# A gated delta-rule attention block with a ternary feed-forward on eight cores: diagonal blocks copied on ScalarE, and the gate product, the output sums and the last convolutions at other places of the step

## Chip, cores and metric

One Trainium2 chip, eight cores, each with its own two sequences of the batch of sixteen. The metric is the device time of the slowest core in microseconds (us). The engines are TensorE (PE), VectorE (DVE), ScalarE (ACT), GpSimd (POOL) and SyncE (SP), which issues the transfers.

## What is computed

```
xn = layernorm(x)                                   # x: 16 x 256 tokens x 256
q, k, v = silu(conv4(xn @ Wq)), ...                 # 16 heads of 128, causal 4-tap convolution per channel
g = exp(-softplus(xn @ Wfa @ Wfb + dt_bias) * exp(A_log)); beta = sigmoid(xn @ Wb)
q, k = l2norm(q) * 128**-0.5, l2norm(k)
for every token t:  S = S * g_t;  S += k_t (v_t - k_t S) beta_t;  o_t = q_t S
o = o * rsqrt(mean(o*o) + 1e-6) * norm_w * sigmoid(xn @ Wga @ Wgb)
out = x + o @ Wo + ffn(xn)                          # ffn: gated, weights rounded to three values
```

## The kernel before

A core has 512 tokens, two sequences of two chunks of 128 tokens. The scan over tokens is done chunk by chunk: products of decayed keys with keys and queries, built up by levels of block size 1, 2, 4, ... 128, then the inverse T of the triangular matrix I+L of each chunk, by the same doubling (blocks of 2, 4, 8, 16 and 32, and one joining of 64), then the solution U and the output.

The heads run through a software pipeline, `step(a, b, c, d, e, p)`, sixteen times. In one step five heads are at work: a = i builds its levels, b = i-1 inverts, d = i-2 solves and makes its output, c = i+1 gets its projections and convolutions, and e = i+2 has its weights split in a high and a low part. Every engine has a queue written by hand in this order, and nothing else orders the work: an instruction waits for semaphores (`now` for this head's value, `before` for that of the head before, `older` for two heads before), and whatever stands behind it on that engine waits too.

The parts that matter here, by their places in the step:

- PE (step at L587): for h in 2, 4, 8, 16, 32 it issues `inv_m` (L478; `inv_m32` L496), level h (L442; `level32` L450), a filler and `inv_t` (L489; `inv_t32` L506, L507). Fillers are halves of the projections of c (`three`, L374 to L376; the first half of k, "k0", stands behind the first `inv_m`), `solve_x` (L542), `solve_1` (L550), `output` (L558 to L560) at h = 8, and `gate2` (L570). Then follow `out_norms` of d (L576, sums of the squared output over the 128 rows), `inv_m64` (L515), `level64` (L459), `inv_t64` (L524), `level128` (L467), `solve_0` (L532), the four transpositions of V (L423), `key_norms` (L405), `diagonal` (L412), level 1 (L442), `spread` of d (L583, needs `rr_ok`), and `proj_g` of e. I call the stretch from `inv_m64` to k0 of the next step the tail.
- k0 waits for `wh_lo` (the last split of that head's weights on POOL, one step earlier) and for `cv3_v` (the last convolution of v on DVE, since both use one bank).
- ACT (step at L978): `out_sq` (L970, square of the output) stands behind the copy for h = 8; `gate2` (L964, tanh of the gate into `sg`, one buffer) and `key_squares` (L873) behind `inv_m64` (L916) and `level32`; then `inv_t64` (L922), tap v (L826) and the rest.
- DVE (step at L1288): `inv_t` (L1244, and transpositions of T at L1248; for h = 16 four transpositions of 32 rows at L1252 which put the diagonal blocks straight in `Tx`), `gate_out` (L1276, gate times output) behind the masks of h = 16, the last convolution of q (L1153) behind it; `inv_t32` (L1259, L1262), `masks32` (L1217); in the tail level 64, `out_norms` (L1281), `inv_first`, `first` (L1159, needs `lv128_mm`), the v convolutions (L1153), `norms` (L1170 to L1176), level 1 (L1189), `masks_0` and `scale_out` (L1286, needs `rb_mm`).
- POOL (step at L1589): `small_cols` (L1505) copies sixteen columns of per-channel constants of c; levels (L1518, L1526); `out_squares` (L1536, adds q squared to the squared output) behind level 16; in the tail level 64, `scales` (L1557, a power, needs `st_ok` of DVE), `split_queries` (L1562), level 1 of c, `scaled_masks` (L1549, needs `b2_ok` of DVE), `split_values` (L1562, signals `wh_lo`).
- SP reloads `wraw` for the next head but one as soon as `wh_lo` has come (L338).

```
397:             last = three(bnk, w0 + t, xh[:, t, :], xl[:, t, :], p, t == 0, t == KT - 1)
574:                 now(pe, u, "os_ok", "og_raw")
581:                 now(pe, u, "rr_ok")
1274:                now(ve, u, "osq_ok", "sg_ok")
1555:                now(gp, u, "st_ok")
```

Of the kernel before, what the change touches and what calls it, by code (L numbers as in the profile page):

```python
# [90 lines left out]
def build(nc, x_d, wh_d, wgb_d, sm_d, wfg_d, wb_d, wo_d, nw_d, wup_d, wgt_d, wdn_d, const_d, out_d):  # L91

    ctx = ExitStack()
    with ctx:  # L94
# [44 lines left out]
        def free_slots(h0, n):  # L139
# [16 lines left out]
        sm = sb("sm", [P, 16])  # L156
# [32 lines left out]
        sg = sb("sg", [P, TOK])  # L189
# [21 lines left out]
                    "ksq_ok", "kodd_ok", "v_norm", "tm_ok", "q32_ok", "q64_ok", "aq_ok", "ax_ok",  # L211
# [7 lines left out]
            "POOL": ["wf_lo", "wh_lo", "sm_ok", "g_sum", "os_ok", "kl2", "kl4", "kl8", "kl16", "kl32", "kl64", "kl128", "nh_ok",  # L219
# [148 lines left out]
        def _(pe):  # L368
# [150 lines left out]
            def inv_t64(u):  # L519

                constant_wait(pe)
                now(pe, u, "m64_ok", "s32_ok")
# [30 lines left out]
            def output(u, p):  # L553

                now(pe, u, "u1_ok", "q32_ok", "q64_ok", "aq_ok")
                for b in range(NB):
                    c0, c1 = 2 * b, 2 * b + 1
                    mm(bS[:, c0 * P:(c0 + 1) * P], U[:, c0, :], AQ[p][:, c0, :], start=True, stop=True)  # L558
                    mm(bS[:, c1 * P:(c1 + 1) * P], U[:, c0, :], AXc[p][:, b, P:2 * P], start=True, stop=False)
                    last = mm(bS[:, c1 * P:(c1 + 1) * P], U[:, c1, :], AQ[p][:, c1, :], start=False, stop=True)  # L560
                last.then_inc(S["o_mm"], 1)
# [25 lines left out]
            def step(a, b, c, d, e, p):  # L587
# [12 lines left out]
                for h in INVERSE:  # L600
# [12 lines left out]
                    if d and h == 8:  # L613
                        output(d, p)
# [19 lines left out]
                v_turn(a, b, c)  # L634
                if c:
                    key_norms(c)
# [142 lines left out]
            for h in INVERSE:  # L779
# [6 lines left out]
                if h == 8:  # L786
                    output(d, 0)
# [13 lines left out]
            output(b, 1)  # L801
# [8 lines left out]
        def _(act):  # L810
# [10 lines left out]
            def tap(u, n):  # L821

                i, c0 = {"k": (0, C_K), "q": (1, C_Q), "v": (2, C_V)}[n]
                now(act, u, "sm_ok", f"proj_{n}")
                before(act, u, f"silu_{n}")
                A(acc[:, i, :], conv_bank(u, i)[:, :], ACT.Copy, scale=sm[:, c0 + 3:c0 + 4]).then_inc(S[f"tap_{n}"], 1)  # L826

            def gate_parts(u):

                now(act, u, "sm_ok", "proj_g")  # L830
                A(grel[:, :], bG[:, :], ACT.Relu, bias=sm[:, C_DT:C_DT + 1])
                A(gbuf[:, :], bG[:, :], ACT.Abs, bias=sm[:, C_DT:C_DT + 1]).then_inc(S["g_read"], 1)
# [11 lines left out]
            def gate_out(u):  # L844

                now(act, u, "g_sum")
                before(act, u, "kq1", "kq2", "kl2")
                A(G[1][:, :], gbuf[:, :], ACT.Exp, scale=sm[:, C_A:C_A + 1]).then_inc(S["g_ready"], 1)
# [63 lines left out]

            def inv_m64(u):
# [46 lines left out]
            def gate2(u):  # L960

                now(act, u, "gg_mm")
                before(act, u, "og_raw")
                A(sg[:, :], bG[:, :], ACT.Tanh, scale=0.5).then_inc(S["sg_ok"], 1)  # L964
# [13 lines left out]
            def step(a, b, c, d, e, p):  # L978
# [12 lines left out]
                if d:  # L991
                    solve(d, p, 1)
                if c and a.h > 0:
                    gate_exp(c)
                    gate_ln(c)
                if e:
# [7 lines left out]
                if d:  # L1004
                    out_sq(d)
# [11 lines left out]
                if c:  # L1017
                    silu(c, "k")
                    silu(c, "q")
# [15 lines left out]
                if b:  # L1035
                    inv_t64(b)
                if c:
# [88 lines left out]
            for h in INVERSE:  # L1126
# [3 lines left out]
                if h == 8:  # L1130
                    out_sq(d)
                if h == 16:
                    gate2(b)
            half_chunks(b)
            inv_m64(b)
            inv_t64(b)
# [5 lines left out]
        def _(ve):  # L1142
# [4 lines left out]
            def conv(u, n, j):  # L1147
# [5 lines left out]
                STT(a, s, sm[:, c0 + 3 - j:c0 + 4 - j], a, ALU.mult, ALU.add).then_inc(S[f"cv{j}_{n}"], 1)  # L1153
# [76 lines left out]
            def inv_first(u, p):  # L1230

                now(ve, u, "ev1")
                before(ve, u, "t16_mm")
# [6 lines left out]
            def inv_t(u, h):  # L1240
# [6 lines left out]
                if h < 16:  # L1247
                    nc.vector.transpose(Tt[:, :, :], Tm[:, :, :]).then_inc(S[f"s{h}_ok"], 1)  # L1248
                else:
                    before(ve, u, "u1_mm")  # L1250
                    for _, _, r in quarters()[0:P // SB]:
                        last = nc.vector.transpose(Tx[r, :, r], Tm[r, :, :])  # L1252
                    last.then_inc(S["s16_ok"], 1)

            def inv_t32(u):

                now(ve, u, "t32_mm")
                before(ve, u, "m64_mm")
# [13 lines left out]
            def gate_out(u):  # L1272
# [3 lines left out]
                STT(OGr[:, :], sg[:, :], 1.0, bS[:, :], ALU.add, ALU.mult).then_inc(S["og_raw"], 1)  # L1276
# [11 lines left out]
            def step(a, b, c, d, e, p):  # L1288
# [4 lines left out]
                fill = {2: ("", "k1"), 4: ("k2", "k3"), 8: ("", "q1"), 16: ("q2", "q3"), 32: ("", "")}  # L1293
# [6 lines left out]
                for h in INVERSE:  # L1300
# [9 lines left out]
                    if h == 16 and d:  # L1310
# [411 lines left out]
```

## Time and profile before

| what | us |
|---|---|
| runs shown (3): lowest, median, highest | 545.85, 547.59, 547.69 |
| the profiled execution's own time | 545.38 |
| its span on the slowest core (core 2) | 543.6 |
| spans of the eight cores | 534.9 to 543.6 |
| mean granted clock of TensorE, by core | 0.915 to 0.939 of full speed |
| busy on core 2: PE, DVE, ACT, POOL | 466.8, 392.5, 337.0, 320.8 |

The profiled execution is within 0.5% of the median, and its time lies 1.8 us above the span of its slowest core. A busy PE is not PE at its peak, since matmuls overlap, and the others' busy times are shares of a pipeline in which they are often ahead.

### The profile page before, as it was taken

Reading aid. Unit: us, or ns where it says so; the run is one execution under the profiler, and the core shown is the slowest. Engines: PE = TensorE matmul, PEld = TensorE weight load, DVE = VectorE, ACT = ScalarE, POOL = GpSimd, SP = SyncE. Lnnn points to the kernel's source line nnn. Section 1 sums busy time; section 2 is a strip of 40 time slices with the busy share of each in tenths; the row PEclk is TensorE's granted clock in tenths of the full one; section 3 lists DMA queues with packets and bytes.
Section 4 is the critical chain, followed back from the end, with each engine's and each line's share of the span. In section 5 each row is a group of like instructions: output and inputs, shape, how many; then the busy total and the mean of one; then the engine's idle time right before and its main releaser. Section 6 shows DMA issues by size and latency. Waiting matters only on the chain. (4 is left out here: it accounts for less than half of the span.)

```text
span 543.6 us, 25885 instructions; the slowest of 8 cores (534.9 to 543.6 us)
## 1 busy us (share of the span) xinstructions
PE 466.8 (86%) x10834; PEld 355.1 (65%) x10834; DVE 392.5 (72%) x966; ACT 337.0 (62%) x765; POOL 320.8 (59%) x470
## 2 busy tenths in 40 slices
PE   2967678899888989798998998989888889799985
PEld 1556566666766766567776776667666667677764
DVE  4987786868778888787876678778989697835132
ACT  3355474667677777776766577767877767614210
POOL 3057575657576867685767567666767677444001
PEclk9978798779798989997979598979999999999999
DMA  8910001010000010100000010101010100000001
GB/s 243 295 40 2 1 2 35 9 37 8 23 23 17 30 36 9 38 8 28 19 23 16 8 38 8 37 7 40 7 37 10 37 8 5 7 4 8 2 1 40
DMA packets 6450, 16.96 MB, mean 31 GB/s; under 512 B 960, under 2 KB 3264, under 8 KB 5824
## 3 DMA queue, kind: packets, MB, share of 16 engines
q1 hardware_dynamic: 6336, 15.32, 9.0%
q8 instruction: 87, 1.43, 1.1%
q14 instruction: 27, 0.22, 0.1%
HBM read 14.79 MB, written 0.52 MB: 28 GB/s over the span
## 5 line engine op out<-in xcount | busy, mean ns | idle before, releaser
L1518 POOL TENSOR_TENSOR G<-G 128x256 f32<-128x256 f32 (+2 forms) x96 | 66.3, 691 | 82.6 <-PE bank L442 67.0
L1153 DVE SCALAR_TENSOR_TENSOR acc<-bank,sm,acc 128x510 f32<-128x510 f32 x144 | 106.3, 738 | 6.5 <-ACT acc L826 5.7
L1189 DVE TENSOR_TENSOR KQ<-KQ,G 128x512 f32<-128x512 f32 (+1 forms) x112 | 83.5, 745 | 35.5 <-PE bank L442 20.8
L1526 POOL TENSOR_TENSOR KL<-KL,G 128x256 f32<-128x256 f32 x96 | 65.8, 686 | 33.9 <-PE bank L459 33.9
L374 PE MATMUL bank<-xh,whi 128*128 128x512 f32 x96 | 48.5, 505 | 10.5 <-DVE acc L1153 9.7
L892 ACT ACTIVATE M<-bank 128x128 f32<-128x128 f32 x80 | 21.8, 272 | 52.0 <-PE bank L478 38.4
L1562 POOL TENSOR_TENSOR wlo<-wraw,whi 128x128 fp32r<-128x128 f32 (+1 forms) x64 | 48.9, 776 | 8.5 <-ACT whi L976 8.5
L1244 DVE TENSOR_TENSOR Tm<-bank,Tm 128x64 f32<-128x64 f32 x64 | 14.0, 219 | 40.4 <-PE bank L489 40.4
L957 ACT ACTIVATE U<-bank,b 128x128 f32<-128x128 f32 x64 | 20.0, 363 | 34.0 <-PE bank L550 22.2
L826 ACT ACTIVATE acc<-bank,sm 128x512 f32<-128x512 f32 x48 | 32.5, 677 | 11.1 <-issue 7.6
L375 PE MATMUL bank<-xl,whi 128*128 128x512 f32 x96 | 39.1, 407 | 0.0
L376 PE MATMUL bank<-xh,wlo 128*128 128x512 f32 x96 | 39.0, 407 | 0.0
L1549 POOL TENSOR_TENSOR mb<-cst,b2n 128x64 f32<-128x64 f32 x80 | 33.9, 438 | 8.5 <-DVE b2n L1176 8.5
L478 PEld LDWEIGHTS bank<-Tm,L 32*32 32x32 f32 x2048 | 22.2, 107 | 23.9 <-issue 23.9
L729 PE MATMUL bank<-wo,OG 128*128 128x256 f32 x128 | 35.7, 404 | 2.3 <-DVE acc L1153 1.5
L442 PE MATMUL bank<-KQ,KL 128*32 128x32 f32 x2048 | 31.1, 200 | 5.1 <-issue 4.9
L489 PE MATMUL bank<-M,Tt 32*32 32x32 f32 x2048 | 30.6, 195 | 5.6 <-issue 5.0
L1536 POOL TENSOR_TENSOR osq<-osq,qsq 128x512 f32<-128x512 f32 x16 | 20.2, 1264 | 23.8 <-ACT osq L970 23.8
L442 PEld LDWEIGHTS bank<-KQ,KL 128*32 128x32 f32 x2048 | 23.6, 113 | 15.2 <-issue 13.2
L489 PEld LDWEIGHTS bank<-M,Tt 32*32 32x32 f32 x2048 | 23.2, 108 | 14.3 <-issue 7.6
L1531 POOL TENSOR_TENSOR gbuf<-gbuf,grel 128x512 f32<-128x512 f32 x16 | 20.9, 1307 | 15.4 <-ACT gbuf L842 15.4
L374 PEld LDWEIGHTS bank<-xh,whi 128*128 128x128 f32 x96 | 18.7, 195 | 17.2 <-POOL wlo L1562 8.1
(165 smaller groups left out, 1277.3 us busy)
## 6 DMA issues: line engine op xcount, KB each, us to landing
wraw<-wh_dram SPq DMA_DIRECT2D x16, 448.0 KB, 3.3
wo<-wo_dram SPq DMA_DIRECT2D x1, 2048.0 KB, 19.5
slots<-wup_dram SPq DMA_DIRECT2D x1, 1024.0 KB, 9.8
slots<-wgt_dram SPq DMA_DIRECT2D x1, 1024.0 KB, 12.2
slots<-wdn_dram SPq DMA_DIRECT2D x1, 1024.0 KB, 14.7
wgb<-wgb_dram SPq DMA_DIRECT2D x16, 64.0 KB, 1.7
xt<-x_dram SPq DMA_DIRECT2D x1, 512.0 KB, 3.3
out_dram<-xt SPq DMA_DIRECT2D x2, 256.0 KB, 2.0
```

What stands on the lines that cost most here:

```text
L374: mm(bnk[:, :], whi[p][:, cols], hi, start=first, stop=False)
L375: mm(bnk[:, :], whi[p][:, cols], lo, start=False, stop=False)
L376: return mm(bnk[:, :], wlo[p][:, cols], hi, start=False, stop=last)
L442: last = mm(bnk[rows, c * SB:(c + 1) * SB].rearrange("p (k n h) -> p k n h", k=2, h=h), left[:, t0:t0 + SB], right, start=True, stop=True)
L489: last = mm(bT[rows, c * SB:(c + 1) * SB], Tt[rows, c, :], M[rows, c, :], start=True, stop=True)
L729: last = mm(out_cols(out_bank, c), OG[:, u.h, c * P:(c + 1) * P], wo[:, u.h, :], start=(u.h == 0 and c % 2 == 0), stop=(u.h == HEADS - 1 a ...
L1153: STT(a, s, sm[:, c0 + 3 - j:c0 + 4 - j], a, ALU.mult, ALU.add).then_inc(S[f"cv{j}_{n}"], 1)
L1189: TT2(o, o, g, ALU.mult).then_inc(S[f"kq{2 * h}"], 1)
L1518: GT(G[2 * h][:, :].unsqueeze(2), g2[:, :, 0, :], g2[:, :, 1, :], ALU.mult)
L1526: GT(o, s, g, ALU.mult).then_inc(S[f"kl{2 * h}"], 1)
L1549: last = GT(mb[:, n, :, :], const(K_SM + BHALF * n, BHALF).unsqueeze(1).to_broadcast([P, NC, BHALF]), b2n[:, :].unsqueeze(2).to_broadcast( ...
L1562: return GT(wlo[p][:, cols], wraw[:, cols], whi[p][:, cols].bitcast(F32), ALU.subtract)
```

## The change

`sg` and nothing else gets a second buffer; the copy of the constants on POOL goes, and its readers take the columns straight from `smalls`. For h = 16 DVE makes one transposition into `Tt`, as for the smaller blocks, and ScalarE copies the four diagonal blocks from it to `Tx` (`whole_chunks`); `inv_t32` on PE reads `Tt`. PE's `output` is issued one sequence at h = 8 and one at h = 16, `out_norms` takes halves of 64 columns where it took quarters of 32 and stands behind the transpositions of V, `key_norms` stands ahead of `inv_t64`, `spread` behind `proj_g`. On ACT `key_squares` goes ahead of `inv_m64`, silu of q behind `level32`, and tanh of the gate and the square of the output behind `inv_t64`. On DVE the last convolution of q goes behind the masks of h = 32, `gate_out` into the tail ahead of `first`, and the second convolution of v, the norms and the sums ahead of the third one. On POOL `out_squares` goes behind level 64, and `scales` and both remaining splits behind level 1 of c.

```diff
-        sm = sb("sm", [P, 16])
-        sg = sb("sg", [P, TOK])
+        sg = [sb(f"sg{p}", [P, TOK]) for p in range(2)]
...
             def inv_t32(u):
-                    whole = Tx[second_rows, c, second_rows]
+                    whole = Tt[second_rows, c, :]
...
             def inv_t64(u):
-                now(pe, u, "m64_ok", "s32_ok")
+                now(pe, u, "m64_ok", "s32_ok", "tx_ok")
...
             def out_norms(u):
-                for c, t0, rows in quarters():
-                    last = mm(bS[rows, c * H:c * H + SUMS], osq[:, t0:t0 + SB], const(K_OSC, SUMS), start=True, stop=True)
+                for c, t0, rows in chunk_halves():
+                    last = mm(bS[rows, c * H:c * H + SUMS], osq[:, t0:t0 + H], const(K_OSC, SUMS), start=True, stop=True)
...
# PE, step
-                    if d and h == 8:
-                        output(d, p)
+                    if d and h in (8, 16):
+                        output(d, p, h // 16)
...
-                if d:
-                    out_norms(d)
                 if b:
                     inv_m64(b, 1 - p)
                 if a:
                     level64(a)
+                if c:
+                    key_norms(c)
                 if b:
                     inv_t64(b)
...
                 v_turn(a, b, c)
+                if d:
+                    out_norms(d)
                 if c:
-                    key_norms(c)
                     diagonal(c)
...
-                if d:
-                    spread(d)
                 level_outputs(a.h, "u1")
                 if e:
                     proj_g(e, p)
+                if d:
+                    spread(d)
...
# ACT
+            def whole_chunks(u):
+                now(act, u, "s16_ok")
+                before(act, u, "u1_mm")
+                for _, _, r in quarters()[0:P // SB]:
+                    last = A(Tx[r, :, r], Tt[r, :, :], ACT.Copy)
+                last.then_inc(S["tx_ok"], 1)
...
-                if d:
-                    out_sq(d)
                 spare(a.h, 8)
...
                 if c:
                     silu(c, "k")
-                    silu(c, "q")
+                if b:
+                    whole_chunks(b)
+                if c:
+                    key_squares(c)
                 if b:
                     inv_m64(b)
                 level32(a, p)
-                if b:
-                    gate2(b)
+                spare(a.h, 32)
                 if c:
-                    key_squares(c)
-                spare(a.h, 32)
+                    silu(c, "q")
...
                 if b:
                     inv_t64(b)
+                    gate2(b)
+                if d:
+                    out_sq(d)
                 if c:
                     tap(c, "v")
...
# DVE
-                if h < 16:
-                    nc.vector.transpose(Tt[:, :, :], Tm[:, :, :]).then_inc(S[f"s{h}_ok"], 1)
-                else:
-                    before(ve, u, "u1_mm")
-                    for _, _, r in quarters()[0:P // SB]:
-                        last = nc.vector.transpose(Tx[r, :, r], Tm[r, :, :])
-                    last.then_inc(S["s16_ok"], 1)
+                nc.vector.transpose(Tt[:, :, :], Tm[:, :, :]).then_inc(S[f"s{h}_ok"], 1)
...
-                fill = {2: ("", "k1"), 4: ("k2", "k3"), 8: ("", "q1"), 16: ("q2", "q3"), 32: ("", "")}
+                fill = {2: ("", "k1"), 4: ("k2", "k3"), 8: ("", "q1"), 16: ("q2", ""), 32: ("", "q3")}
...
-                    if h == 16 and d:
-                        gate_out(d)
...
-                if d:
-                    out_norms(d)
                 spare(a.h, 64)
                 inv_first(a, p)
+                if d:
+                    gate_out(d)
                 if c:
                     first(c)
                     conv(c, "v", 1)
+                    conv(c, "v", 2)
+                    norms(c)
+                if d:
+                    out_norms(d)
                 if c:
-                    norms(c)
+                    conv(c, "v", 3)
                     up(c, 1)
-                    conv(c, "v", 2)
-                    conv(c, "v", 3)
                     masks_0(c)
...
# POOL
-                if c:
-                    small_cols(c)
...
-                if d:
-                    out_squares(d)
                 output_weights(a)
...
                 up(a, 64)
                 if d:
-                    scales(d)
-                if e:
-                    split_queries(p)
+                    out_squares(d)
                 spare(a.h, 64)
                 if c:
                     up(c, 1)
+                if d:
+                    scales(d)
+                if c:
                     scaled_masks(c, 0)
                 if e:
+                    split_queries(p)
                     split_values(e, p)
```

Behind the loop, `output` of the last head is issued in two parts, on ACT `out_sq` of the last but one goes from h = 8 to h = 32 and `gate2` behind `inv_m64`, and on DVE `gate_out` of the last but one goes behind the loop over h.

## Rows read from the trace of the kernel before

**Rows 1.** The page: the span of the slowest core.

```profile
span 543.6 us, 25885 instructions; the slowest of 8 cores (534.9 to 543.6 us)
```

**Rows 2.** Windows: stretch, length, busy us of PE, PEld, DVE, ACT, POOL; clock, DMA.

```profile
386.63:412.34 25.71, 22.75 (x655) 17.04 (x656) 21.84 (x57) 19.81 (x45) 18.90 (x28) 1.00 0.08 24
...
273.38:304.37 30.99, 28.29 (x655) 21.03 (x656) 22.22 (x60) 19.82 (x45) 19.25 (x29) 0.78 0.07 20
...
412.34:420.97 8.63, 7.57 (x175) 5.88 (x176) 7.80 (x21) 7.07 (x22) 6.20 (x9) 1.00 0.01 4
273.38:283.86 10.48, 10.12 (x175) 8.29 (x176) 7.19 (x21) 7.33 (x22) 6.40 (x9) 0.67 0.01 2
...
430.60:434.00 3.40, 1.78 (x87) 1.19 (x90) 1.35 (x6) 2.37 (x5) 1.56 (x3) 0.99 0.02 5
```

**Rows 3.** Waits of TensorE: who, for whom, us in total, times, longest.

```profile
PE bank L515 <- DVE Tm L1259: 11.3, 11, 1.4
PE bank L374 <- DVE acc L1153: 9.7, 16, 1.0
PEld bank L374 <- POOL wlo L1562: 8.1, 11, 1.0
```

**Rows 4.** Timeline, TensorE, 411 to 421 us: start, duration, what [idle before].

```profile
411.13 0.43 PE L576 MATMUL bank<-cst,osq 128*32 128x4 f32 x32
412.34 0.65 PE L515 MATMUL bank<-Tm,LT 64*64 64x64 f32 x8 [0.78 <-DVE Tm L1259]
...
413.68 0.68 PE L524 MATMUL bank<-Tx,M 64*64 64x64 f32 x8
...
417.60 1.16 PE L583 MATMUL bank<-cst,rr 128*128 128x128 f32 x8
...
420.97 0.47 PE L374 MATMUL bank<-xh,whi 128*128 128x512 f32 x1 [0.21 <-DVE acc L1153]
```

**Rows 5.** Timeline, ScalarE, 404 to 419 us.

```profile
404.46 0.60 ACT L970 ACTIVATE osq<-bank 128x512 f32<-128x512 f32 x1
...
415.01 0.36 ACT L922 ACTIVATE Tx<-bank 64x256 f32<-64x256 f32 x1
...
418.41 1.25 ACT L940 ACTIVATE AQ<-AQc 32x128 f32<-32x128 f32 x4
```

**Rows 6.** Timeline, VectorE, 408 to 421 us.

```profile
408.25 1.25 DVE L1252 STREAM_TRANSPOSE Tx<-Tm 32x128 f32<-32x128 f32 x4
...
409.80 0.68 DVE L1276 SCALAR_TENSOR_TENSOR OGr<-sg,bank 128x512 f32<-128x512 f32 x1
...
415.65 1.23 DVE L1159 TENSOR_TENSOR KQ<-kq,G 128x1024 f32<-128x1024 f32 x1 [0.24 <-PE bank L467]
...
418.05 1.34 DVE L1189 TENSOR_TENSOR KQ<-KQ,G 128x512 f32<-128x512 f32 x1
419.31 1.51 DVE L1153 SCALAR_TENSOR_TENSOR acc<-bank,sm,acc 128x508 f32<-128x508 f32 x2
```

**Rows 7.** Timeline, GpSimd, 278 us and 407 to 421 us.

```profile
278.65 1.61 POOL L1518 TENSOR_TENSOR G<-G 128x256 f32<-128x256 f32 x1 [0.19 <-issue]
...
407.67 1.26 POOL L1536 TENSOR_TENSOR osq<-osq,qsq 128x512 f32<-128x512 f32 x1
...
414.94 1.02 POOL L1557 TENSOR_TENSOR rr<-st,cst 128x4 f32<-128x4 f32 x1 [0.64 <-DVE st L1281]
...
417.43 0.61 POOL L1518 TENSOR_TENSOR G<-G 128x256 f32<-128x256 f32 x1
418.00 0.83 POOL L1526 TENSOR_TENSOR KL<-kq,G 128x256 f32<-128x256 f32 x1
418.80 0.99 POOL L1549 TENSOR_TENSOR mb<-cst,b2n 128x64 f32<-128x64 f32 x2
419.75 0.74 POOL L1562 TENSOR_TENSOR wlo<-wraw,whi 128x256 fp32r<-128x256 f32 x1
```

**Rows 8.** The page, transfers: what, queue, how many, size, us to landing.

```profile
wraw<-wh_dram SPq DMA_DIRECT2D x16, 448.0 KB, 3.3
```

More of the change, by code:

```diff
@@ L218, in build @@
                       "og_ok"],
-            "POOL": ["wf_lo", "wh_lo", "sm_ok", "g_sum", "os_ok", "kl2", "kl4", "kl8", "kl16", "kl32", "kl64", "kl128", "nh_ok",
+            "POOL": ["wf_lo", "wh_lo", "g_sum", "os_ok", "kl2", "kl4", "kl8", "kl16", "kl32", "kl64", "kl128", "nh_ok",
                      "mb0", "mb1", "mb2", "wo_ok", "rr_ok"],
@@ L551, in solve_1, with output @@
                 last.then_inc(S["u1_mm"], 1)
-            def output(u, p):
+            def output(u, p, b):
                 now(pe, u, "u1_ok", "q32_ok", "q64_ok", "aq_ok")
[L556 to L561, printed above, removed]
+                c0, c1 = 2 * b, 2 * b + 1
+                mm(bS[:, c0 * P:(c0 + 1) * P], U[:, c0, :], AQ[p][:, c0, :], start=True, stop=True)
+                mm(bS[:, c1 * P:(c1 + 1) * P], U[:, c0, :], AXc[p][:, b, P:2 * P], start=True, stop=False)
+                last = mm(bS[:, c1 * P:(c1 + 1) * P], U[:, c1, :], AQ[p][:, c1, :], start=False, stop=True)
+                if b == NB - 1:
+                    last.then_inc(S["o_mm"], 1)
             def gate2(u, c):
@@ L785, in _ @@
                     solve_1(d)
-                if h == 8:
-                    output(d, 0)
+                if h in (8, 16):
+                    output(d, 0, h // 16)
                 inv_t32(b) if h == 32 else inv_t(b, h)
@@ L800, in _ @@
             outputs(INVERSE_OUTPUTS, "u1")
-            output(b, 1)
+            for half in range(NB):
+                output(b, 1, half)
             outputs(INVERSE_OUTPUTS, "o")
@@ L823, in tap @@
                 i, c0 = {"k": (0, C_K), "q": (1, C_Q), "v": (2, C_V)}[n]
-                now(act, u, "sm_ok", f"proj_{n}")
+                now(act, u, f"proj_{n}")
                 before(act, u, f"silu_{n}")
-                A(acc[:, i, :], conv_bank(u, i)[:, :], ACT.Copy, scale=sm[:, c0 + 3:c0 + 4]).then_inc(S[f"tap_{n}"], 1)
+                A(acc[:, i, :], conv_bank(u, i)[:, :], ACT.Copy, scale=smalls[:, u.h, c0 + 3:c0 + 4]).then_inc(S[f"tap_{n}"], 1)
             def gate_parts(u):
-                now(act, u, "sm_ok", "proj_g")
-                A(grel[:, :], bG[:, :], ACT.Relu, bias=sm[:, C_DT:C_DT + 1])
-                A(gbuf[:, :], bG[:, :], ACT.Abs, bias=sm[:, C_DT:C_DT + 1]).then_inc(S["g_read"], 1)
+                now(act, u, "proj_g")
+                A(grel[:, :], bG[:, :], ACT.Relu, bias=smalls[:, u.h, C_DT:C_DT + 1])
+                A(gbuf[:, :], bG[:, :], ACT.Abs, bias=smalls[:, u.h, C_DT:C_DT + 1]).then_inc(S["g_read"], 1)
             def gate_exp(u):
@@ L846, in gate_out @@
                 now(act, u, "g_sum")
+                if u.h == 0:
+                    act.wait_ge(S["decay_ok"], 2)
                 before(act, u, "kq1", "kq2", "kl2")
-                A(G[1][:, :], gbuf[:, :], ACT.Exp, scale=sm[:, C_A:C_A + 1]).then_inc(S["g_ready"], 1)
+                A(G[1][:, :], gbuf[:, :], ACT.Exp, scale=smalls[:, u.h, C_A:C_A + 1]).then_inc(S["g_ready"], 1)
             def silu(u, n):
@@ L962, in gate2 @@
                 now(act, u, "gg_mm")
-                before(act, u, "og_raw")
-                A(sg[:, :], bG[:, :], ACT.Tanh, scale=0.5).then_inc(S["sg_ok"], 1)
+                older(act, u, "og_raw")
+                A(sg[u.h % 2][:, :], bG[:, :], ACT.Tanh, scale=0.5).then_inc(S["sg_ok"], 1)
             def out_sq(u):
@@ L1232, in inv_first @@
                 now(ve, u, "ev1")
-                before(ve, u, "t16_mm")
+                before(ve, u, "t32_mm", "tx_ok")
                 TT2(Tt[:, :, :], L[p][:, 0, :, :], const(K_IDB, SB).unsqueeze(1).to_broadcast([P, NC, SB]), ALU.add)\
@@ L1499, in _ @@
             GT = nc.gpsimd.tensor_tensor
-            def small_cols(u):
-                constant_wait(gp)
-                before(gp, u, "cv3_k", "cv3_q", "cv3_v", "g_ready")
-                nc.gpsimd.tensor_copy(sm[:, :], smalls[:, u.h, :]).then_inc(S["sm_ok"], 1)
             def up(u, h):
@@ L1659, in _ @@
             split(Unit(0), 0)
-            gp.wait_ge(S["decay_ok"], 2)
-            small_cols(first)
             gate_sum(first)
```

21 lines of the change are left out of this document (10 added, 11 removed).

## The prediction, made before the change was run

> **What bounds the kernel now.** The span is 543.6 us in an execution of 545.4 us [rows 1]. I cut it by the windows view into steps, from one `inv_m64` on PE to the next, because a pipeline's price is its step. At full clock a step takes 25.71 us, and PE is busy for 22.75 of it; DVE, ACT and POOL stand at 18.9 to 21.8 [rows 2]. PE sets the step, and its clock is the second term: a step at a mean granted clock of 0.78 took 30.99 us. Then the waits of PE, by who ended them: `inv_m64` waits for DVE's copy of the 32 block (11 times, 11.3 us, up to 1.4), and k0 waits for the last convolution of v (16 times, 9.7 us, up to 1.0) while its weight load is put down to the split on POOL (8.1 us) [rows 3]. These two waits overlap, so all that a reordering can take from the waits is about 0.7 us at `inv_m64` (11.3 over 16 heads) and 0.6 at k0 in each step, apart from the clock. The reader should see that `wlo` is already nearly last at k0: in the step shown the split ends at 420.49 (419.75 plus 0.74 [rows 7]) and k0 starts at 420.97 [rows 4].
>
> **Part one: what is taken from in front of `inv_m64`.** PE's sums leave that place (one slot of some 0.35; the row says 0.43 with its tail [rows 4]). DVE loses, between the T of block 16 and the copy that PE waits for, three of the four transpositions (1.25 for four, so 0.94), the gate product (0.68) and a convolution (0.75, half of the 1.51 for two) [rows 6]: 2.4 us against a longest wait of 1.4, so that wait goes. ScalarE's four copies cost what four such copies take now, 1.25 us [rows 5], and lie beside DVE and PE; they must be ready for `inv_t64` only. If their cover goes, `inv_m64`'s copy is late by at most 1.25, less the silu of q (0.6) moved behind it. Gain: 0.35 + 0.78 in the step shown, **1.15 us**; 1.05 by the mean wait, 1.75 by the longest.
>
> **Part two: the tail.** Today, counted from `inv_m64` at 412.34: `inv_t64` 1.34, `spread` 5.26, k0 8.63 [rows 4]. Now I walk the new orders with the durations of the rows.
>
> - `key_norms` goes ahead of `inv_t64` and waits for the last convolution of q, which is now behind the masks of h = 32: `inv_t64` at about 2.0 (between 1.6, no wait, and 2.4).
> - ACT: copy after `inv_t64` from 2.7 (its matmuls take 0.68 [rows 4]), 0.36; tanh 0.55; square 0.60 [rows 5]. The square of the output stands behind all three: ready at 4.2.
> - POOL adds q squared, 1.26 [rows 7]: 5.5. DVE does the gate product, 0.68, to 4.9. Only then comes `first`, 1.23 [rows 6], which started at 3.31 before.
> - `first` and POOL get in each other's way. POOL's 128x256 product took 0.61 where `first` was over, and 1.61 at 278.65, a step in which the two ran together [rows 7]; the other way round, DVE's product that began 0.05 behind POOL's took 1.34 [rows 6, 7], about twice what DVE needs for as many columns of `first` (half of 1.23). So I let `first` wait for POOL and take it from 5.5 to 6.7. With no such wait it ends at 6.1; that is the lower bound of this term.
> - DVE goes on: two convolutions 1.51, norms at most 0.4 (418.05 less 415.65, less 1.23 and 0.75 [rows 6]), sums 0.15: `st_ok` at 8.8. POOL's power, 1.02 [rows 7]: 9.8. PE has long finished `proj_g` and waits at `spread`: today 5.26, then 9.8, where its own work would bring it at some 6.8.
> - POOL then does the masks 0.99 and now two splits, 0.74 each [rows 7]: `wh_lo` at 12.3. So **k0 at 12.3 instead of 8.63, +3.65 us**; +3.05 if `first` and POOL do not meet.
>
> The Trainium skill (SBUF — State Buffer, "Who interferes with whom") says that a DVE instruction with two SBUF inputs and a GpSimd one that reads SBUF exclude each other, the one that starts first blocking the other. The 1.61 and the 1.34 agree. By that rule the tail is the longer of the two sums; without it, the shorter.
>
> A full-clock step is so 2.5 us longer (3.65 - 1.15). In a step whose tail runs at 0.67 of the clock the tail takes 10.48 now [rows 2]; the walk on ACT, DVE and POOL is as long as before, only `inv_t64` is later by some 0.7, so 13.0: +2.5 - 1.15 = +1.35. Of the twelve steps that have both d and e, I put half in each kind: 6 x 2.5 + 6 x 1.35 = **+23**. Step 14 has `spread` but no split: +3. Steps 0 and 1 have no d: 0. The last step and the drain: `sg` in two buffers lets ACT go on, -1. Removing the copy of constants (0.20, POOL, in its idle time), `output` in two halves and half as many matmuls for the sums (same columns): 0; the cover is PE's own queue and POOL's wait for level 2. SP's reload of `wraw` is moved back with `wh_lo`; it lands 3.3 us after issue [rows 8] and ACT needs it some 7 us behind k0: 0. Sum +25.
>
> **The clock.** 0.22 of the clock are worth 5.28 us in a step (30.99 less 25.71), 0.24 us for a hundredth. Before the fall to the lower level (1.2 GHz) at 434.0, PE was busy for 1.78 of 3.40 us [rows 2]. The new tail has 3.0 us of waiting at `spread` and about 1.2 at k0, close together, so I expect a fall in each step where now about two of three have one: a mean clock of 0.87 instead of 0.91, 1.0 us in each of 14 steps, half of it inside waits that exist anyway: +8 (0 to +25).
>
> The sum is 545.4 + 25 + 8 = 578 for the profiled execution. The median of the runs shown is 2.2 us above that execution: **580 us**. The forecast's own range is 562 to 602.
>
> **The rivals.**
>
> - *The waits go and nothing follows* (faster). It needs the square of the output some 3.5 us earlier than I have it, or a DVE that reaches the sums by 5.8. Then 1.15 in 14 steps, 0.6 at k0 in 13 and 1 in the drain are gained, 25 us, and fewer falls, 4: 518 to 522 us. For it: PE is the bound and both named waits are attacked. Against: the chain square, product, `first`, two convolutions, norms, sums, power is in strict order on two engines, and it begins only behind `inv_t64`. Chance 0.14.
> - *Even*: the new waits are as long as the removed ones (the tail grows by 1.15 only), 545 to 550 us. Against: even without the meeting of DVE and POOL the tail grows by 3. Chance 0.09.
> - *The clock collapses* (slower still): two falls in each step, mean clock 0.75, 0.16 x 24 = 3.9 us in 14 steps, half hidden: 27 instead of 8, with the tail at its upper bound 600 to 610. For it: the waits of the new tail lie together. The Trainium skill (TensorE: Matmul & The Clock Gate, "HAM oscillation — how this bites in real kernels") tells of kernels that lose their clock anew in every iteration with a gap in it; the fall at 434.0 behind a half-idle stretch agrees. Chance 0.14.
> - *My forecast*: 0.63.
>
> That the change does not do what it says I leave at nothing: each moved call is in the diff.
>
> **How the numbers follow.** The measurement can tell about 0.5% (3 us) from no change. Faster 0.14, same 0.09, and slower 0.77 from the last two. The range 540 to 602 takes in the forecast's own, most of "even" and the near part of the collapse; outside are the faster case and the far collapse, some 0.2.
>
> **What would show it.** In the profile after: `inv_m64` no longer waits for DVE (right for part one); `spread` waits for POOL's power by about 3 us in each step; k0's weight load waits for `wlo` by about 1 us, with the square of the output 4 to 4.5 us behind `inv_m64`; falls of the clock behind `spread`. I am wrong if `spread` starts less than 7 us behind `inv_m64`, or if the tail at full clock is under 10 us.

## The result, and the profile after

The changed kernel took 572.77 us (median of 4 runs) against 546.72 us for the kernel before in the same comparison: a ratio of 1.047, 95% interval 1.043 to 1.051. Slower, by 26 us; I had forecast 580 us, slower.

The page of the changed kernel, its slowest core:

```profile
span 569.8 us, 25371 instructions; the slowest of 8 cores (561.9 to 569.8 us)
...
PE 476.3 (84%) x10578; PEld 363.8 (64%) x10578; DVE 375.7 (66%) x918; ACT 355.6 (62%) x829; POOL 312.3 (55%) x454
```

VectorE has less to do, ScalarE more, and the span is 26 us longer than in [rows 1]. TensorE has 256 matmuls fewer and is yet busy for 9.5 us more (476.3 for 466.8), which goes with the lower clock below; the other 17 us are idle time. So what is added is waiting and clock, not work. The waits of TensorE, in the changed kernel (core 6; L582 is `spread`, L575 the sums, L404 the key norms, L373 the first matmul of a projection, among them k0 and `proj_g`):

```profile
PE bank L582 <- POOL rr L1557: 17.5, 14, 2.6
...
PE bank L575 <- POOL osq L1536: 10.8, 12, 1.2
...
PE bank L404 <- DVE acc L1166: 9.3, 14, 0.8
...
PE bank L373 <- ACT Vn L889: 5.4, 12, 1.2
...
PE bank L373 <- POOL wlo L1562: 3.0, 3, 1.6
```

The wait at `inv_m64` is gone, and k0's for the convolution [rows 3] but for one time. In their place stand the first four of these, and the largest is `spread` for the power on GpSimd. How they hang together is in the timeline of one tail (core 6; `inv_m64` starts at 425.19):

```profile
425.19 0.65 PE L514 MATMUL bank<-Tm,LT 64*64 64x64 f32 x8
...
427.08 0.44 PE L404 MATMUL bank<-cst,ksq 128*32 128x4 f32 x32 [0.66 <-DVE acc L1166]
...
428.26 0.38 ACT L933 ACTIVATE Tx<-bank 64x256 f32<-64x256 f32 x1
428.54 0.58 ACT L975 ACTIVATE sg<-bank 128x512 f32<-128x512 f32 x1
...
429.02 0.58 ACT L981 ACTIVATE osq<-bank 128x512 f32<-128x512 f32 x1
...
429.64 0.69 DVE L1283 SCALAR_TENSOR_TENSOR OGr<-sg,bank 128x512 f32<-128x512 f32 x1 [1.32 <-ACT osq L981]
429.68 1.27 POOL L1536 TENSOR_TENSOR osq<-osq,qsq 128x512 f32<-128x512 f32 x1 [2.76 <-ACT osq L981]
...
430.24 1.79 DVE L1172 TENSOR_TENSOR KQ<-kq,G 128x1024 f32<-128x1024 f32 x1
...
430.91 1.60 POOL L1518 TENSOR_TENSOR G<-G 128x256 f32<-128x256 f32 x1
...
431.00 0.64 PE L575 MATMUL bank<-cst,osq 128*64 128x4 f32 x16 [0.93 <-POOL osq L1536]
...
432.94 0.47 PE L373 MATMUL bank<-fh,whi 128*128 128x512 f32 x1 [0.34 <-ACT Vn L889]
...
433.94 0.15 DVE L1288 TENSOR_SCALAR st<-bank 128x4 f32<-128x4 f32 x1
...
434.18 1.02 POOL L1557 TENSOR_TENSOR rr<-st,cst 128x4 f32<-128x4 f32 x1 [0.87 <-DVE st L1288]
...
435.25 2.08 PE L582 MATMUL bank<-cst,rr 128*128 128x128 f32 x8 [1.37 <-POOL rr L1557]
...
435.71 1.41 POOL L1562 TENSOR_TENSOR wlo<-wraw,whi 128x256 fp32r<-128x256 f32 x2
...
437.84 0.80 PE L373 MATMUL bank<-xh,whi 128*128 128x512 f32 x1
```

Read it from the top: the square ends 4.4 us behind `inv_m64`; gate product and addition start on it at once; `first` follows and takes 1.79, since it waits for the addition; the sums on VectorE come at 8.75, the power ends at 10.0, `spread` starts at 10.06. My walk had 4.2, 8.8, 9.8 and 9.8. TensorE itself reaches `spread` at 8.7 (1.37 before its start), since it has already waited for the key norms, for the sums and at `proj_g`. Before, `spread` stood 5.26 behind [rows 4].

Windows of the changed kernel: a whole step and its tail on core 2 at full clock, and the tail of the timeline above:

```profile
451.00:479.00 28.00, 23.34 (x639) 17.44 (x640) 20.71 (x54) 20.17 (x49) 17.84 (x28) 1.00 0.02 6
451.00:463.00 12.00, 8.21 (x192) 6.61 (x192) 9.54 (x25) 9.23 (x28) 8.13 (x12) 1.00 0.01 3
```

```profile
425.19:437.84 12.65, 9.24 (x192) 7.58 (x192) 9.27 (x23) 8.90 (x26) 8.15 (x12) 0.86 0.01 1
```

In the full-clock tail k0 still waits a little for the split:

```profile
462.96 0.50 PE L373 MATMUL bank<-xh,whi 128*128 128x512 f32 x1 [0.38 <-POOL wlo L1562]
```

In the steps taken at full clock, one before and one after, the tail takes 12.0 us where it took 8.63 [rows 2], and the rest of the step 16.0 where it took 17.1 (25.71 less 8.63).

Since single steps differ, I took the starts of `inv_m64` on all eight cores, eleven steps each: the mean step went from 27.2 us at a mean clock of 0.932 to 29.0 us at 0.893. Split at k0, the mean tail grew from 9.4 to 12.6 us and the mean rest shrank from 17.8 to 16.4. Before, 37 of these 88 tails ran whole at full clock; after, one did, the one in the window above. Between the first and the last `inv_m64` the clock fell 10 times on a core before (9 to 11), and 15 times after (14 to 16). One of the four runs of the change, and the profiled execution of e4, were in a slower state in which the cores of one die have a lower clock: the ratios leave such runs out, and from e4 only places within its steps are read.

### The profile page after: what moved, and what is told of

Its sections match the earlier page's. It is cut to its first block, busy times and chain, and to the rows that moved or that the text cites. A ratio compares the mean times of both kernels' runs of the same rounds, so it can differ in the third digit from the quotient of the medians.

```text
span 569.8 us, 25371 instructions; the slowest of 8 cores (561.9 to 569.8 us)
## 1 busy us (share of the span) xinstructions
PE 476.3 (84%) x10578; PEld 363.8 (64%) x10578; DVE 375.7 (66%) x918; ACT 355.6 (62%) x829; POOL 312.3 (55%) x454
## 4 chain that ended last, share of the span: by engine, by line
PE 55%; issue 15%; POOL 10%; DVE 2%; POOLq 0%; DVEq 0%
PE bank L373 6%; PE bank L729 5%; PE bank L582 5%; PE bank L477 5%; PE bank L441 5%; PE bank L488 4%; POOL G L1518 4%; PE bank L374 4%; PE bank L375 3%; POOL KL L1526 3%; PE bank L569 3%; POOL rr L1557 2%; PE bank L556 2%; PE bank L541 2%; PE bank L449 2%
## 5 line engine op out<-in xcount | busy, mean ns | idle before, releaser
L1518 POOL TENSOR_TENSOR G<-G 128x256 f32<-128x256 f32 (+2 forms) x96 | 72.4, 754 | 114.9 <-PE bank L441 84.9
L1202 DVE TENSOR_TENSOR KQ<-KQ,G 128x512 f32<-128x512 f32 (+1 forms) x112 | 78.5, 701 | 56.7 <-PE bank L441 35.9
L1166 DVE SCALAR_TENSOR_TENSOR acc<-bank,smalls,acc 128x510 f32<-128x510 f32 x144 | 106.4, 739 | 6.4 <-ACT acc L827 5.1
L373 PE MATMUL bank<-xh,whi 128*128 128x512 f32 x96 | 51.1, 532 | 4.0 <-POOL wlo L1562 3.0
L827 ACT ACTIVATE acc<-bank,smalls 128x512 f32<-128x512 f32 x48 | 32.9, 685 | 24.3 <-PE bank L375 24.1
L1562 POOL TENSOR_TENSOR wlo<-wraw,whi 128x128 fp32r<-128x128 f32 (+1 forms) x64 | 43.4, 698 | 8.1 <-ACT whi L987 8.1
L582 PE MATMUL bank<-cst,rr 128*128 128x128 f32 x128 | 29.6, 405 | 17.5 <-POOL rr L1557 17.5
L582 PEld LDWEIGHTS bank<-cst,rr 128*128 128x128 f32 x128 | 25.6, 295 | 23.9 <-POOL rr L1557 23.8
L477 PE MATMUL bank<-Tm,L 32*32 32x32 f32 x2048 | 32.2, 202 | 1.0 <-issue 0.8
L1293 DVE TENSOR_TENSOR OG<-OGr,bank 128x512 f32<-128x512 f32 x16 | 11.0, 688 | 33.0 <-PE bank L582 33.0
L1549 POOL TENSOR_TENSOR mb<-cst,b2n 128x64 f32<-128x64 f32 x80 | 29.3, 382 | 5.4 <-DVE b2n L1189 5.4
L1172 DVE TENSOR_TENSOR KQ<-kq,G 128x1024 f32<-128x1024 f32 x16 | 26.8, 1675 | 6.2 <-PE bank L466 6.1
```

The lines of the kernel that those rows point to most:

```text
L373: mm(bnk[:, :], whi[p][:, cols], hi, start=first, stop=False)
L477: last = mm(bM[rows, c * SB:(c + 1) * SB], L[p][rows, LEVELS.index(h), c, :], Tm[rows, c, :], start=True, stop=True)
L582: last = mm(bS[:, c * P:(c + 1) * P], rr[:, c:c + 1].to_broadcast([P, P]), const(K_ID, P), start=True, stop=True)
L1166: STT(a, s, smalls[:, u.h, c0 + 3 - j:c0 + 4 - j], a, ALU.mult, ALU.add).then_inc(S[f"cv{j}_{n}"], 1)
L1202: TT2(o, o, g, ALU.mult).then_inc(S[f"kq{2 * h}"], 1)
L1518: GT(G[2 * h][:, :].unsqueeze(2), g2[:, :, 0, :], g2[:, :, 1, :], ALU.mult)
```

## The experiments

The ratio is to runs of the kernel before in the same comparison, whose medians were 546.7 to 548.2 us. "step" and "clock" are those means over 88 steps of the profiled execution; "spread" and "k0" are their starts behind `inv_m64` in steps on core 2 (two numbers: full and lowered clock). Of e4 only the last two are given.

| kernel | median us | ratio to before, 95% | step | clock | spread | k0 |
|---|---|---|---|---|---|---|
| before | 546.72 | 1 | 27.2 | 0.932 | 5.3 | 8.6 |
| the change | 572.77 | 1.047 (1.043 to 1.051) | 29.0 | 0.893 | 10.0 | 12.0, 12.6 |
| e1 chain put back | 527.54 | 0.963 (0.955 to 0.972) | 25.6 | 0.991 | 5.8 | 9.2 |
| e2 chain alone | 563.44 | 1.033 (1.025 to 1.040) | 28.6 | 0.946 | 9.2 | 10.7, 12.0 |
| e3 splits ahead of power | 575.73 | 1.054 (1.048 to 1.060) | 29.3 | 0.894 | 10.5 | 13.1 |
| e4 sums early | 567.46 | 1.040 (1.034 to 1.046) | | | 8.5 | 12.1 |
| e5 e1, split for v early | 514.80 | 0.940 (0.936 to 0.944) | 24.7 | 0.991 | 5.8 | 8.2 |
| e6 copies alone | 528.03 | 0.964 (0.958 to 0.969) | 26.1 | 0.966 | 5.3 | 8.6 |
| e7 no addition | 570.42 | 1.040 (1.033 to 1.047) | 28.5 | 0.905 | 9.9 | 11.8, 12.5 |
| e8 first ahead of gate product | 565.71 | 1.033 (1.027 to 1.038) | 28.2 | 0.911 | 9.6 | 11.7, 12.4 |
| e9 square early | 549.27 | 1.004 (1.001 to 1.007) | 27.1 | 0.956 | 8.8 | 10.7 |
| e10 e6, split for v early | 524.86 | 0.958 (0.954 to 0.961) | 25.6 | 0.982 | 5.3 | 8.5 |

**e1, the change with the chain put back.** The diff against the changed kernel has VectorE's part. In the same way the square goes back behind `query_squares` on ACT; both parts of `output` to h = 8, the sums ahead of `inv_m64` and `spread` ahead of `proj_g` on PE; the addition ahead of `output_weights`, and the power and the split for q behind level 64 on POOL.

```diff
 # DVE
+                    if h == 16 and d:
+                        gate_out(d)
...
                 masks64(a, p)
+                if d:
+                    out_norms(d)
                 spare(a.h, 64)
                 inv_first(a, p)
-                if d:
-                    gate_out(d)
...
                     norms(c)
-                if d:
-                    out_norms(d)
-                if c:
                     conv(c, "v", 3)
```

> The changed kernel with the moved chain put back: square, product, sums, power, spread and the order of the splits as before; kept are the copies on ScalarE, the second gate buffer, the early key norms, the late convolution of q, the early convolutions of v and the sums by halves. If the chain square, gate product, first, sums, power, spread is what costs (my theory), spread no longer waits for the power, the wait at inv_m64 stays away, and the time is below the kernel before, 525 to 540 us (ratio 0.96 to 0.99). Rival, the copies on ScalarE or the early key norms cost the time: it stays above 560 us. Rival, the front part gains nothing: 545 to 549.

527.5 us, ratio 0.963: the time is below the kernel before, as the theory of the chain wants, and the rival that blames the copies or the key norms falls. One move of the change has not been named yet: on ScalarE the second part of the solution (`solve(d, p, 1)`) goes behind the exponential and the logarithm of the gate. e1 keeps it, so it is not what costs the time either. A step and a tail of e1 on core 2 at full clock, and what TensorE still waits for at k0:

```profile
160.80:185.60 24.80, 22.85 (x644) 17.35 (x640) 20.58 (x54) 20.94 (x50) 19.01 (x28) 1.00 0.09 25
392.90:402.10 9.20, 7.50 (x179) 6.05 (x176) 8.03 (x21) 8.96 (x27) 7.31 (x10) 1.00 0.01 2
```

```profile
PE bank L373 <- POOL wlo L1562: 12.6, 14, 1.3
```

**e2, the chain alone on the kernel before.** With a second `sg` buffer, `output` in two parts and `spread` behind `proj_g`. VectorE's tail is as in the change; GpSimd's is level 64, addition, level 1 of c, split for q, power, masks, split for v.

```diff
 # PE
-                if d:
-                    out_norms(d)
                 if b:
                     inv_m64(b, 1 - p)
...
                 v_turn(a, b, c)
+                if d:
+                    out_norms(d)
...
 # ACT
                 if b:
                     inv_t64(b)
+                if d:
+                    out_sq(d)
                 if c:
                     tap(c, "v")
```

> The kernel before with the moved chain alone (output in two parts, square, product, sums, power and spread at the new places, a second gate buffer, which the order needs); the transpositions stay on VectorE, key norms and the last convolution of q at the old places, and the split for q ahead of the power. My theory: spread waits for the power in each step and the step grows by some 3 us less what the sums and the gate product no longer hold up: 565 to 585 us. Rival, the splits behind the masks are the cost and not the chain: within 1% of before, 542 to 553.

563.4 us, just under the expected range, ratio 1.033. The chain alone makes the kernel slower. Its wait at `inv_m64` is still 9.6 us on core 2 where it was 11.3, though the gate product is gone from in front of it. The run also shows something that I had not expected: on this kernel the rest of the change costs a further 1.4% (1.033 to 1.047), though it gains 3.7% without the chain (e1). In e2 `spread` stands 9.2 behind `inv_m64` and in the change 10.0. One of the differences is that the key norms stand ahead of `inv_t64`, at whose end the chain begins: `inv_t64` stands 1.2 behind `inv_m64` in e2 and 2.3 in the change (medians of the 88 steps), and the waits above have the key norms waiting for the late convolution of q (9.3 us in all). That this is the reason is read from the traces; the key norms were not moved by themselves.

**e3, both splits ahead of the power.**

```diff
                 if c:
                     up(c, 1)
+                if e:
+                    split_queries(p)
+                    split_values(e, p)
                 if d:
                     scales(d)
                 if c:
                     scaled_masks(c, 0)
-                if e:
-                    split_queries(p)
-                    split_values(e, p)
```

> The changed kernel with both remaining splits of the weights ahead of the power on GpSimd. My theory: the splits (1.4 us together) partly fill GpSimd's wait for the sums, so the power is some 0.3 to 0.6 us later and spread too, while k0 no longer waits for the split: a step at full clock is 0 to 1 us shorter, 560 to 573 us. If the splits were the main cost: under 555.

575.7 us, above the expected range (560 to 573): a miss. Its timeline on core 2 (`inv_m64` at 132.16), GpSimd's splits and power and TensorE's `spread`:

```profile
140.23 1.42 POOL L1562 TENSOR_TENSOR wlo<-wraw,whi 128x256 fp32r<-128x256 f32 x2
...
141.62 1.01 POOL L1557 TENSOR_TENSOR rr<-st,cst 128x4 f32<-128x4 f32 x1
...
142.68 2.07 PE L582 MATMUL bank<-cst,rr 128*128 128x128 f32 x8 [1.85 <-POOL rr L1557]
```

The sums were there at 141.13 and the power waited behind the splits: `spread` 0.5 later, as expected, and k0 0.5 later too (13.1). So k0 was not held by the split in such a step but by `spread`, whose matmuls ran at the lower clock (2.07 instead of 1.16 us).

**e4, the small sums on VectorE ahead of the convolutions of v**, and on GpSimd `scales(d)` ahead of `up(c, 1)`.

```diff
 # DVE
                     first(c)
+                if d:
+                    out_norms(d)
+                if c:
                     conv(c, "v", 1)
                     conv(c, "v", 2)
                     norms(c)
-                if d:
-                    out_norms(d)
-                if c:
                     conv(c, "v", 3)
```

> The changed kernel with the small sums on VectorE straight behind first, ahead of the convolutions of v, and the power ahead of level 1 of c on GpSimd. My theory: the power no longer waits for two convolutions and the norms (about 2 us), spread starts near 8 us behind inv_m64 instead of 10, but VectorE waits for the sums of TensorE, and level 1 and the masks are a power later: the splits come at about 12 as before, k0 with them, so the step stays: 565 to 573. If spread alone set the step, 1.5 to 2 us a step less: 545 to 552.

567.5 us, inside the expected range. Core 2, `inv_m64` at 136.17:

```profile
144.68 1.05 PE L582 MATMUL bank<-cst,rr 128*128 128x128 f32 x8
...
146.23 1.94 POOL L1562 TENSOR_TENSOR wlo<-wraw,whi 128x256 fp32r<-128x256 f32 x2
...
148.23 0.50 PE L373 MATMUL bank<-xh,whi 128*128 128x512 f32 x1 [2.11 <-POOL wlo L1562]
```

`spread` comes 1.5 us earlier and waits for nothing; k0 stays at 12.1 and waits 2.11 for the split. With e3 this gives both limits of the tail. In the timeline of the changed kernel the split ends 11.9 behind `inv_m64` and `spread` with its matmuls 12.1: an earlier `spread` alone leaves k0 to the split, earlier splits alone leave it to `spread`.

**e7, the addition of q squared left out.**

```diff
 # PE
-                now(pe, u, "os_ok", "og_raw")
+                now(pe, u, "osq_ok", "og_raw")
...
 # POOL
-                if d:
-                    out_squares(d)
```

> The changed kernel without the addition of q squared on GpSimd (the term that stands for the epsilon of the q norm is left out of the output's norm); TensorE's sums wait for the square on ScalarE only. My theory: first no longer meets that addition (it takes 1.23 instead of 1.68) and the sums of TensorE wait 1 us less, so the sums on VectorE and with them the power and spread come 0.5 to 0.7 us earlier: spread at 9.3 to 9.5, k0 at 11.3 to 11.6, 0.7 to 1.0 us less a step: 558 to 565. If the addition were the head of the chain with its whole 1.26: k0 at 10.8, 553 or less.

570.4 us, above the expected range; its interval overlaps that of the change, so what it gains is not certain, and `spread` moved by 0.1 only: a miss. `first` takes 1.66 us in the median where it takes 1.79 in the change, and not 1.23: without the addition, GpSimd's next product (L1517 in that kernel) starts just ahead of it. In the step shown `first` takes 1.41:

```profile
425.54 0.61 POOL L1517 TENSOR_TENSOR G<-G 128x256 f32<-128x256 f32 x1 [3.04 <-issue]
...
425.83 1.41 DVE L1171 TENSOR_TENSOR KQ<-kq,G 128x1024 f32<-128x1024 f32 x1
...
426.12 1.83 POOL L1525 TENSOR_TENSOR KL<-kq,G 128x256 f32<-128x256 f32 x1
```

The meeting of the two engines moved to another instruction. (The run also leaves out ScalarE's wait ahead of the square of q.)

**e8, `first` ahead of the gate product.**

```diff
                 inv_first(a, p)
+                if c:
+                    first(c)
                 if d:
                     gate_out(d)
                 if c:
-                    first(c)
                     conv(c, "v", 1)
```

> The changed kernel with first ahead of the gate product on VectorE. first needs level 128 and not the square of the output, so it can run before the square is ready and without meeting GpSimd's addition; the gate product then follows. My theory: the convolutions and the sums behind both come 0.5 to 1.2 us earlier, spread at 8.9 to 9.4: 555 to 566 us. Rival, the chain is set by the square and GpSimd alone: no difference, 570 to 575.

565.7 us, inside the range only at its upper end; `spread` at 9.6 instead of 10.0, a miss (8.9 to 9.4 expected). The timeline on core 2 (`inv_m64` at 364.53) has `first`, GpSimd's addition and TensorE's sums:

```profile
368.70 1.23 DVE L1172 TENSOR_TENSOR KQ<-kq,G 128x1024 f32<-128x1024 f32 x1 [1.04 <-PE bank L466]
...
369.02 2.03 POOL L1537 TENSOR_TENSOR osq<-osq,qsq 128x512 f32<-128x512 f32 x1 [2.76 <-ACT osq L981]
...
371.10 0.64 PE L575 MATMUL bank<-cst,osq 128*64 128x4 f32 x16 [1.66 <-POOL osq L1537]
```

Now `first` starts earlier and it is the addition that waits: 2.03 instead of 1.27, and TensorE's sums with it.

**e9, the square put back ahead of the tail.**

```diff
 # ACT
                     inv_m(b, 32)
+                if d:
+                    out_sq(d)
+                if b:
                     half_chunks(b)
...
                     gate2(b)
-                if d:
-                    out_sq(d)
```

> The changed kernel with the square of the output on ScalarE put back ahead of the tail (behind the copy of block 32), all other orders as changed. The square is then ready before inv_m64, so gate product, addition and first no longer wait for inv_t64. My theory: the chain's head is the square behind inv_t64, but behind it VectorE's own work (first, two convolutions, norms) still stands ahead of the sums: spread at about 9.0 instead of 10.0, k0 at 11.0 to 11.5, 1 us less a step, and the silu and the copies on ScalarE 0.5 us later: 552 to 565 us. If the late square alone were the cost: spread below 7, 535 or less.

549.3 us, below the expected range: this one instruction at its earlier place takes back 23 of the 26 us. It is not the whole price of the chain, for the gain of the front part is in this kernel too. Against e1, which keeps the front part and has no chain, the ratio goes from 0.963 to 1.004 in e9 and to 1.047 in the change. So the late square makes about half, and what stays in e9 the other half: the product, the sums and `spread` at their new places, the order on GpSimd, `output` in two parts. These were not told apart. Core 2, `inv_m64` at 350.58:

```profile
352.27 1.52 POOL L1537 TENSOR_TENSOR osq<-osq,qsq 128x512 f32<-128x512 f32 x1
...
354.32 0.69 DVE L1284 SCALAR_TENSOR_TENSOR OGr<-sg,bank 128x512 f32<-128x512 f32 x1
...
354.92 1.22 DVE L1173 TENSOR_TENSOR KQ<-kq,G 128x1024 f32<-128x1024 f32 x1
...
358.05 0.15 DVE L1289 TENSOR_SCALAR st<-bank 128x4 f32<-128x4 f32 x1
```

The addition is over before `first` starts, the sums come at 7.5, `spread` at 8.8, k0 at 10.7. I had expected `spread` 1.0 earlier, and it came 1.2 earlier; k0, 10.7 in full-clock steps, is earlier than expected too (11.0 to 11.5). The mean step fell by 1.9, and the clock rose from 0.893 to 0.956.

**e6, the copies on ScalarE alone, on the kernel before.** `whole_chunks(b)` as in the change stands behind silu of k on ACT, and `inv_t32` on PE reads `Tt`.

```diff
 # DVE
-                if h < 16:
-                    nc.vector.transpose(Tt[:, :, :], Tm[:, :, :]).then_inc(S[f"s{h}_ok"], 1)
-                else:
-                    before(ve, u, "u1_mm")
-                    for _, _, r in quarters()[0:P // SB]:
-                        last = nc.vector.transpose(Tx[r, :, r], Tm[r, :, :])
-                    last.then_inc(S["s16_ok"], 1)
+                nc.vector.transpose(Tt[:, :, :], Tm[:, :, :]).then_inc(S[f"s{h}_ok"], 1)
...
 # ACT
                 if c:
                     silu(c, "k")
+                if b:
+                    whole_chunks(b)
+                if c:
                     silu(c, "q")
```

> The kernel before with the diagonal blocks alone changed: one transposition on VectorE, four copies on ScalarE behind silu of k. VectorE has 0.94 us less ahead of the copy that inv_m64 waits for, so that wait falls from up to 1.4 to some 0.4, 0.5 to 0.9 us in 15 steps, and the clock falls less often: 530 to 541 us. Rival: ScalarE becomes late at inv_t64 and nothing is gained: 545 to 549; slower by more than 2 us if the copies hold up silu of q and the norms of the keys.

528.0 us, ratio 0.964, a little better than expected, and not to be told from e1 (0.963). (The steps in the table differ more, since the profiled executions took 523.4 us in e1 and 529.5 in e6.) The wait at `inv_m64`, and k0's that stays:

```profile
PE bank L374 <- DVE acc L1165: 11.4, 15, 1.3
...
PE bank L515 <- DVE Tm L1265: 2.7, 5, 0.6
```

11.3 us of waiting on that core became 2.7, and the time fell by about 20 us. The clock rose with it, from 0.932 to 0.966, with 2 to 5 falls on a core instead of 9 to 11. Steps that ran whole at full clock went from 26.0 to 25.2 us in the median (28 and 60 of the 88), which is 0.8 of the 1.1 us that the mean step lost.

**e5 and e10, the split for v early.** On e1 and on e6:

```diff
                 if e:
                     split_queries(p)
+                    split_values(e, p)
...
                     scaled_masks(c, 0)
-                if e:
-                    split_values(e, p)
```

> The kernel of e1 (chain put back) with the split for v straight behind the split for q on GpSimd, ahead of level 1 of c and the masks. In e1 k0 still waited 1.0 us for that split in each full-clock step. If that wait is real, k0 starts 8.2 to 8.6 us behind inv_m64 instead of 9.2, 0.6 to 1.0 us less in 13 steps: 515 to 521 us. Rival: level 1 and the masks come 0.7 later and take the wait's place (level 2 or the masks wait): 525 to 530.

> The kernel of e6 (before, with the copies on ScalarE alone) and the split for v straight behind the split for q. If the copies carry the whole front part of the change, and k0's wait is for the convolution of v as much as for the split (before, both came within 0.5 us), this gains only 0 to 0.3 us a step, 524 to 529, and the rest of e5's 515 comes from the early convolutions of v. Rival: the split alone holds k0, 514 to 518.

e5 took 514.8 us, ratio 0.940, just under the expected 515, and e10 524.9, ratio 0.958, inside its range. On e1, with its early convolutions of v, the split was k0's only wait, and moving it is worth 2.3% (0.963 to 0.940). On e6 k0 waits for the convolution as well, and the intervals of e6 and e10 overlap. e5 is the best kernel of the study, faster than both. A step of it on core 2:

```profile
231.60:255.60 24.00, 23.07 (x641) 17.56 (x640) 20.47 (x53) 20.82 (x49) 18.41 (x28) 1.00 0.09 26
```

In it TensorE is busy for 23.07 of 24.00 us; hardly any waiting is left to take.

## Why the prediction was right, and where it was not

1. **Part one** (gain of 1.15 us ahead of `inv_m64`): held. The step outside the tail went from 17.1 to 16.0 in the steps shown, and from 17.8 to 16.4 in the mean of the 88. What I did not price is what it is worth on its own: e6 gained some 20 us where the waits that it took away make 8.6 on that core (11.3 less 2.7), and its clock is higher. In the change this could not show, since the clock fell in the new tail anyway.
2. **The tail** (3.65 us longer at full clock, k0 at 12.3): measured 3.3, k0 at 12.0, in the one full-clock tail; `spread` 10.0 for 9.8. `first` took 1.79 for the 1.8 between 4.9 and 6.7. e1 and e2 show the chain as the cause from both sides, e9 the price of its head.
3. **The wait at `spread`**: this step failed. I had TensorE there at 6.8 and waiting 3.0 in each step. It waited 1.25 in the mean (17.5 in 14 times), since it waits three times before: for the key norms (0.66 in the timeline), at the sums for GpSimd's addition (0.93) and at `proj_g` (0.34). I had moved the sums behind the transpositions of V and given them no wait. The start of `spread` was right all the same, because the power on GpSimd sets it, whenever TensorE arrives.
4. **The split** at the end of the tail: this step failed. I had k0 wait about 1 us for it in each step; it waited 0.4 at full clock and not at all at the lower one. The masks took 0.58 instead of 0.99, the two splits 1.41 instead of 1.48, and at the lower clock `spread` took 2.08 instead of 1.16. e3 shows it: with the splits ahead nothing is gained.
5. **Two kinds of steps** (six at +2.5, six at +1.35): the second held, the first did not occur. The 26 steps of before with a mean clock of 0.86 to 0.90 have a median of 27.6 us, the 64 of after 29.1: +1.5. But only one tail of 88 ran at full clock, which agrees with the fall in each step that the prediction itself forecasts and not with its count of six. That step took 28.0, 2.0 more than the median of the 28 full-clock steps before (26.0; the 25.71 shown is a short one). With all twelve at +1.35 the term would have been 16 and not 23.
6. **The clock** (+8 us): a fall in each step, as forecast (15 for 10), and a mean clock lower by 0.04 (0.932 to 0.893), as forecast; but not behind `spread`. Counted over twelve tails a core, 91 of 108 falls began 7.6 to 10.7 us behind `inv_m64`, around the waits and `spread` itself, against 0 to 3 us in two of three cases before. A straight line through step against clock (26.2 us and 0.15 us a hundredth before, 27.7 and 0.12 after) gives an estimate of 0.5 of the 1.8 us that a step grew for the lower clock, which leaves 1.3 for the waits.
7. **The ends.** Step 14: 31.7 to 34.6 us in the mean of the cores, +2.9 for +3. The next, without c: 25.3 to 26.9, +1.6, where I had -1 with the drain; the drain stayed at 21.4 to 21.6 on most cores. My sum left out that this step has the chain too: `spread` at 7.0 instead of 4.8.
8. **The sum**: +33 forecast for the profiled execution, +26 measured. I had 1.9 for the waits and 0.6 for the clock in a step, and 1.8 came for both: 0.7 less in twelve steps, some 8 us, by points 4 and 5, and 2.6 more at the end, by point 7. Two errors of opposite sign bring the sum closer than its parts.

Of the rivals, "nothing follows" is what e1 is, with the chain taken out: 527.5 where I gave 518 to 522; k0 still waits for the split there, and with that gone too (e5) it is 514.8. The collapse of the clock (0.75) did not come: 0.893.

That `first` and GpSimd hold each other up is shown in both orders: `first` is longer when the addition starts ahead of it (1.79, with 1.27 for the addition), the addition when `first` does (2.03 and 1.23, e8), and `first` is back at 1.22 when the addition is over before (e9). The Trainium skill (SBUF — State Buffer, "Who interferes with whom") has the same: the one that starts first holds the other up.

## What to carry to other kernels

An operation that is moved to where its own engine has room takes everything behind it along: write down the whole chain, over all engines, from its latest input to the instruction that the bounding engine waits for, and see what queue work stands ahead of each link. Where two chains end within half a microsecond, as `spread` and the split do here, shortening one shows the other (e4: k0 0.5 earlier for 1.5 at `spread`); price both before you move either. And test parts of a large change by themselves: here one part was worth -3.6% and another +3.3%, and the good one was lost in the sum. When TensorE is the bound, a small wait can cost more than its length: in e6 some 20 us for 8.6 us of waits, with fewer falls of the clock.

## What the runs showed of the hardware that I had not expected

- Waits of less than 2 us in a step of 26 go with falls of the clock. Without the wait at `inv_m64` (up to 1.4 us) the falls within the loop went from 9 to 11 on a core to 2 to 5 (e6), and to 0 to 4 in e1; the mean clock of the steps from 0.932 to 0.966 and 0.991. Of the 1.1 us that e6's mean step lost, 0.3 to 0.5 are the clock's by two estimates: what full-clock steps alone leave over (0.8 of 1.1), and 0.034 of the clock at 0.15 us a hundredth. No run here changes the clock and nothing else.
- Taking one of two conflicting instructions away does not free the other: in e7 `first` still took 1.66 us in the median instead of 1.23, beside another product of GpSimd.
